# A second attention with plain row maxima only, another order of TensorE's work, and outputs turned by TensorE

## The edit

The table of key sums and differences goes, with its arithmetic, stores and loads. All maxima are plain reductions, but for the first 22 items of the first group, where sums and differences are made by accumulating two matmuls in PSUM from the keys and their negated upper half. TensorE's order is now score fill, maxima fill, other work, values. ScalarE copies the raw outputs from PSUM, TensorE turns them, VectorE scales them out of PSUM, and TensorE turns them again ahead of a projection with one matmul a tile. The next batch's states, queries and keys are made in the third group of a batch instead of the second, and GpSimd scales the inputs of three batches during the first group.

```diff
-        LEAD = 24
-        ABS = (2, 5, 8, 11, 14)
+        LEAD = 22
-        TOPS1_AT, TOPS0_AT = 11, 27
-        TURN1_AT, INVERT1_AT, SCALED1_AT, TURN0_AT, SCALED0_AT = 2, 4, 12, 18, 24
-        HELD = {TURN1_AT: (), TURN1_AT + 1: (0, 1), TURN0_AT: (), TURN0_AT + 1: (16, 17)}
-        PROJECT_AT, LAST_PROJECT_AT = (14, 20), 26
-        HS_AT, QK_AT, LV_AT = (0, 3), (6, 9), 14
+        TOPS_AT, OUTPUTS_AT = (28, 12), (20, 4)
+        COPIED_AT = (17, 1)
+        AO_AT, PROJECT_AT, LAST_PROJECT_AT = (7, 22), 14, 25
+        HS_AT, QK_AT, LV_AT = (6, 9), (14, 16), 18
...
+        gap = [a2.take(S).rearrange("p (i c) -> p i c", i=2) for _ in range(2)]
...
 # TensorE
                 def maxima(n, par, m, dst):
                     qt, pr, kh = m // 4, m // 2 % 2, m % 2
-                    k, at = (kpm_rows[par], 1 - kh) if is_abs(n, m) else (k_rows[par], kh)
...
+                    first = is_first(n) and m < LEAD
+                    ends = (k_rows[0][:, 0:HALF], k_rows[0][:, HALF:] if kh else k_minus) if first else \
+                        (k_rows[par][:, kh * HALF:(kh + 1) * HALF],)
+                    for e, k in enumerate(ends):
+                        for i in range(2):
...
+                def turn_outputs(n, h):
+                    pe.wait_ge(raw_copied, 2 * n + h + 1)
+                    for x in range(2):
+                        last = nc.tensor.transpose(SPARE[:, x * P:(x + 1) * P], out_heads[h][:, x * P:(x + 1) * P],
+                                                   ident[:, :])
+                    last.then_inc(out_turned, 1)
...
                         scores(par, u, slot(gi, u, 0))
+                        g, m = divmod(LEAD + u, ITEMS)
+                        if not (last and g):
...
+                            maxima(n + g, (par + g) % 2, m, slot(gi, u, 1))
+                        spare(b, gi, u, last)
                         if u >= 2:
-                            for v in HELD.get(u, (u - 2,)):
-                                values(n, par, v)
+                            values(n, par, u - 2)
                         elif at_least(n, 1):
                             values(n - 1, 1 - par, ITEMS + u - 2)
-                        spare(b, gi, u, last)
...
-                        maxima(n + g, (par + g) % 2, m, slot(gi, u, 1))
 # ScalarE
                     for u in range(ITEMS):
                         exp(n, u, slot(gi, u, 0))
-                        g, m = divmod(LEAD + u, ITEMS)
-                        if not (last and g) and is_gap(n + g, m):
-                            difference(n + g, m, slot(gi, u, 1), sum_before(n + g, m))
+                        if u == COPIED_AT[1] and at_least(n, 1):
+                            copy_outputs(n - 1, 1)
+                        if u == COPIED_AT[0]:
+                            copy_outputs(n, 0)
...
+                    nc.scalar.copy(out_heads[h], OT[:, h * HALF // 2:(h + 1) * HALF // 2]).then_inc(raw_copied, 1)
 # VectorE, before the groups
-                inputs(dve, 1)
...
-                nc.vector.tensor_tensor(kpm[KROWS, 0:HALF], k[:, 0:HALF], k[:, HALF:], ALU.add)
-                nc.vector.tensor_tensor(kpm[KROWS, HALF:], k[:, 0:HALF], k[:, HALF:], ALU.subtract).then_inc(kpm_ready, 1)
...
-                inputs(dve, 2)
-                inputs(dve, 3)
...
 # VectorE, in the groups
-                    if not is_abs(n, m):
+                    if not (is_first(n) and m < LEAD):
                         dve.wait_ge(mx_done, ITEMS * n + m + 1)
                         nc.vector.tensor_reduce(half_tops[:, kh, qt, 2 * pr:2 * pr + 2],
                                                 src.rearrange("p (i c) -> p i c", i=2), AX.X, ALU.max).then_inc(top_done, 1)
...
+                def normalise(b, gi, h):
+                    k = 2 * number(b, gi) + h + 1
+                    dve.wait_ge(out_turned, k)
+                    v = SPARE[:, 0:HALF // 2].rearrange("p (c r) -> p c r", r=ROWS)
+                    nc.vector.reciprocal(out_rden, v[:, :, 2 * KD:2 * KD + 2]).then_inc(out_inverted, 1)
...
+                    nc.vector.tensor_tensor(o, v, r, ALU.mult).then_inc(out_scaled, 1)
 # GpSimd
+                    if is_first(n):
+                        for first in range(1, B):
+                            pool_inputs(first)
```

More of the change, by code:

```diff
@@ L86, in build @@
     out_dram = out.rearrange("b (t p) d -> p (b t) d", p=P)
-    q_dram, k_dram, kpm_dram = (nc.dram_tensor(f"latent_{name}", (B, GROUPS, ROWS, GH, S), BF16, kind="Internal").ap()
-                                for name in ("q", "k", "kpm"))
+    q_dram, k_dram = (nc.dram_tensor(f"latent_{name}", (B, GROUPS, ROWS, GH, S), BF16, kind="Internal").ap()
+                                for name in ("q", "k"))
     with ExitStack() as ctx:
@@ L679, in _ @@
                 act.wait_ge(rows_filled, 2)
-                for dram, first in ((q_dram, zero_rows), (k_dram, minus_rows), (kpm_dram, zero_rows)):
+                for dram, first in ((q_dram, zero_rows), (k_dram, minus_rows)):
                     for rows, src in ((slice(0, TOPROWS), first), (slice(TOPROWS + PRODUCTS * KD, ROWS), zero_rows)):
@@ L887, in build @@
         lat_vals = a2.take(NT * LAT).rearrange("p (t c) -> p t c", t=NT)
-        q_rows, k_rows, kpm_rows = ([a2.take(S // 2, BF16) for _ in range(2)] for _ in range(3))
+        q_rows, k_rows = ([a2.take(S // 2, BF16) for _ in range(2)] for _ in range(2))
+        k_minus = a2.take(HALF // 2, BF16)
         v_cols = [a2.take(T * GH * ROWS).rearrange("p (t j c) -> p t j c", t=T, j=GH) for _ in range(2)]
[L890 to L893, removed]
+        ow_rows = a2.take(D)
+        out_heads = [a2.take(HALF // 2) for _ in range(2)]
+        out_rden = a2.take(2 * HALF // 2 // ROWS).rearrange("p (c a) -> p c a", a=2)
+        ao = a2.take(T * LAT).rearrange("p (h t g r) -> p h t g r", h=2, t=GH, g=GROUPS)
+        aoT = a2.take(HALF)
         half_tops = a2.take(2 * T * GH).rearrange("p (k t j) -> p k t j", k=2, t=T)
@@ L897, in build @@
         top_parts = a2.take(T * P // 2, BF16).rearrange("p (t j r) -> p t j r", t=T, j=GH)
-        gap = a2.take(S).rearrange("p (i c) -> p i c", i=2)
+        gap = [a2.take(S).rearrange("p (i c) -> p i c", i=2) for _ in range(2)]
         e_probs = [a2.take(S) for _ in range(4)]
         hsT, hs_now = a2.take(S), a2.take(S)
-        qk, qk_rest, kpm, kpm_rest = (a2.take(S) for _ in range(4))
+        qk, qk_rest = a2.take(S), a2.take(S)
         qk_part = [a2.take(S // 2, BF16) for _ in range(PARTS)]
-        kpm_part = [a2.take(S // 2, BF16) for _ in range(PARTS)]
         LEFT = NT - NORMED
@@ L958, in is_first @@
             return isinstance(n, int) and n == 0
[L960 to L972, removed]
-        def tops_by(n, m):
[L976 to L984, removed]
+        def tops_by(n, m):
+            if is_first(n) and m < LEAD:
+                return m // 2 + 1
+            return ITEMS * n + m + 1 - LEAD // 2
         def batch_tiles(v, b, first, count):
@@ L1045, in load_ow @@
                 def load_ow():
[L1046 to L1051, removed]
+                    for g in range(GROUPS):
+                        for parity in range(2):
+                            for a in range(2):
+                                at, row = 16 * g + 8 * parity + 4 * a, 16 * g + 8 * a + 4 * parity
+                                sp.dma_start(ow_rows[at:at + KD, :], o_w[row:row + KD, :]).then_inc(ow_in, 16)
                 def group(b, gi, last=False):
@@ L1068, in group @@
                         sp.wait_ge(parts_out, 16 * STORES * GROUPS)
-                    if prepares(b) and gi == 0:
+                    if prepares(b) and gi == 1:
                         wait_apart(sp, hs_ready, b + 2)
@@ L1074, in group @@
                                      ).then_inc(states_in, 16)
-                    if prepares(b) and gi in (1, 2):
-                        for c in ((0,), (1, 2))[gi - 1]:
+                    if prepares(b) and gi == 2:
+                        for c in range(PARTS):
                             for g in range(GROUPS):
                                 store_part(b + 1, g, c)
-                            for g in range(GROUPS):
-                                store_kpm(b + 1, g, c)
                     if isinstance(b, int) and b == B - 1 and gi == 1:
@@ L1099, in _, with turn_states @@
             def _(pe):
-                def turn_states(src, h, dst):
-                    for t in range(GH):
+                def turn_states(src, h, dst, two):
+                    for t in range(2 * two, 2 * two + 2):
                         last = nc.tensor.transpose(dst[:, t * P:(t + 1) * P], src[:, GH * h + t, :], ident[:, :])
-                    last.then_inc(hsT_ps, 1)
+                    if two == 1:
+                        last.then_inc(hsT_ps, 1)
                 def queries_keys(h, dst):
@@ L1143, in maxima @@
                     qt, pr, kh = m // 4, m // 2 % 2, m % 2
```

(139 more changed lines are left out.)

210 lines of the change are left out of this document (64 added, 146 removed).

## The computation

```python
x = x + layernorm(attn1(layernorm(x)))   # 16 heads of 64, causal; states 4 x 1024 x 128
# then a latent attention and a mixture of experts:
Q = (hs @ q_w + q_b)[..., first 4 of each head's 8]   # 16 heads, 4 wide
K = hs @ k_w + k_b                                    # 16 heads, 4 wide
V = hs @ v_w + v_b
attn = softmax(Q K^T / 2)                             # 1024 x 1024 for each head and batch
ao = concat(attn @ V) padded from 64 to 128
mla_out = ao @ o_w + o_b
moe = sum over top 2 of 8 experts of combine * (gelu(mla_out @ w1 + b1) @ w2 + b2)
x = x + layernorm(hs + 0.3 * moe)                     # hs = layernorm(x)
```

## Where the time went without the edit

| what | value |
|---|---|
| three runs | 1906.33, 1903.35, 1904.30 us; median 1904.3 |
| the profiled execution | 1917.99 us, its span 1916.3 us |
| TensorE busy | 1651.5 us, 86% of the span |
| VectorE busy | 1397.3 us, 73% |
| ScalarE busy | 1273.9 us, 66% |
| GpSimd busy | 392.5 us, 20% |
| mean granted TensorE clock | 0.931 |
| exponentials of the second attention (line 1298) | 512, from 917.4 to 1683.3 us, mean 1028 ns |
| absolute values (line 1305) | 88, mean 1023 ns |

### One profiled run, no edit

The page is one execution under the profiler, slowest core; times in us unless marked ns, Lnnn a source line. Parts: engine busy times, 40 slices in busy tenths (PEclk is TensorE's granted clock), DMA queues, the critical chain, the costliest instruction groups (busy, mean ns, idle before and its releaser), DMA issues. The chain is left out here.

```text
span 1916.3 us, 40640 instructions
## 1 busy us (share of the span) xinstructions
PE 1651.5 (86%) x14982; PEld 732.3 (38%) x14982; DVE 1397.3 (73%) x2330; ACT 1273.9 (66%) x1224; POOL 392.5 (20%) x532
## 2 busy tenths in 40 slices
PE   1499999999999999963788898888888988889995
PEld 1244444444444444431222232223322232266774
DVE  5067777888888888886677777776777677547888
ACT  4276666666666666633777777776777678855776
POOL 4011212333333333322022002200120111120004
PEclk8599999999999999975899999997998799989998
DMA  4411000000000000005011001100110010000001
GB/s 116 91 49 38 35 34 35 35 34 34 34 35 35 34 34 34 3 2 117 1 42 43 18 29 43 43 18 30 42 43 17 18 40 18 2 14 9 15 11 44
DMA packets 54106, 65.64 MB, mean 34 GB/s; under 512 B 11189, under 2 KB 36309, under 8 KB 53975
## 3 DMA queue, kind: packets, MB, share of 16 engines
q1 hardware_dynamic: 51328, 59.00, 10.5%
q10 hardware_dynamic: 2646, 4.90, 1.3%
HBM read 19.30 MB, written 14.68 MB: 18 GB/s over the span
## 5 line engine op out<-in xcount | busy, mean ns | idle before, releaser
L1298 ACT ACTIVATE arena<-psum 128x1024 f32<-128x1024 f32 x512 | 517.2, 1028 | 180.5 <-PE psum L1120 171.2
L1497 DVE TENSOR_REDUCE arena<-psum 128x2 f32<-128x1024 f32 x336 | 406.1, 1221 | 97.8 <-PE psum L1147 95.5
L642 ACT ACTIVATE arena<-psum 128x2048 f32<-128x2048 f32 (+1 forms) x160 | 273.5, 1709 | 232.5 <-PE psum L527 229.8
L1135 PE MATMUL psum<-arena 128*32 128x256 f32 x4096 | 345.4, 418 | 1.4
L697 POOL TENSOR_SCALAR_AFFINE_SELECT arena<-arena 128x512 f32<-128x512 f32 (+1 forms) x160 | 169.5, 1076 | 592.3 <-ACT arena L642 592.3
L544 PE MATMUL psum<-arena,hs 128*64 128x512 f32 (+3 forms) x1536 | 283.0, 496 | 2.7 <-POOL arena L697 2.2
L1120 PE MATMUL psum<-arena 32*128 32x512 bf16 x1024 | 207.4, 403 | 88.8 <-DVE arena L1497 52.7
L1147 PE MATMUL psum<-arena 32*128 32x512 bf16 x1024 | 209.9, 411 | 35.9 <-DMA arena<-latent_kpm 13.2
L527 PE MATMUL psum<-arena 64*128 64x512 f16 (+3 forms) x2304 | 216.3, 325 | 4.9 <-DVE arena L732 3.6
L732 DVE TENSOR_TENSOR arena<-arena 128x1024 f16<-128x1024 f32 x64 | 78.4, 1225 | 180.0 <-ACT arena L621 180.0
L1504 DVE CUSTOM_DVE_ANT_0 arena<-psum,arena 128x512 f32<-128x512 f32 x176 | 114.6, 689 | 109.9 <-PE psum L1147 94.5
(11 more groups left out here) (211 smaller groups left out, 2268.4 us busy)
## 6 DMA issues: line engine op xcount, KB each, us to landing
arena<-arena SPq DMA_DIRECT2D x32, 512.0 KB, 3.0
arena<-arena SPq DMA_DIRECT2D x48, 128.0 KB, 2.3
arena<-latent_q SPq DMA_DIRECT2D x64, 64.0 KB, 2.0
arena<-latent_k SPq DMA_DIRECT2D x64, 64.0 KB, 2.0
arena<-latent_kpm SPq DMA_DIRECT2D x64, 64.0 KB, 2.0
arena<-arena SPq DMA_DIRECT2D x32, 96.0 KB, 2.6
X<-in_L_attn_states SPq DMA_DIRECT2D x4, 512.0 KB, 12.7
arena<-arena SPq DMA_DIRECT2D x32, 64.0 KB, 1.8
```

What stands on the lines that cost most here:

```text
L642: nc.scalar.activation(probs[g], SC[:, :, 0:WIDTH[g]], ACT.Exp, scale=DH ** -0.5).then_inc(exp_done, 1)
L1135: last = nc.tensor.matmul(OT[ROWS * c:ROWS * (c + 1), h * HALF // 2:(h + 1) * HALF // 2], v_cols[par][:, kt, 2 * pr + i, :], e_probs[u % 4 ...
L1298: nc.scalar.activation(e_probs[u % 4], src, ACT.Exp, scale=KD ** -0.5).then_inc(e_done, 1)
L1497: nc.vector.tensor_reduce(half_tops[:, kh, qt, 2 * pr:2 * pr + 2], src.rearrange("p (i c) -> p i c", i=2), AX.X, ALU.max).then_inc(top_don ...
```

## Timing with the edit

| | before | after |
|---|---|---|
| median | 1905.3 us (1903.35 to 1913.37, 4 runs) | 1794.2 us (1792.4 to 1805.83, 4 runs) |
| profiled execution, its span | 1917.99, 1916.3 us | 1805.83, 1803.8 us |
| mean granted clock | 0.931 | 0.947 |

Both profiled executions took about 12 us more than the median of their kernel, so their spans compare fairly with each other, but less well with the profiles of the experiments, most of which lie near their medians. All medians and ratios go by runs in the faster of the chip's two states; one run in the slower, of the kernel with the addition moved alone, took 2167.5 us at a granted clock of 0.811.

What follows compares the result with a forecast made beforehand. VectorE was taken to become the limit of the second attention. From 1904.3 us, 58 less there, 14 less ahead of its exponentials and 2 more at the end gave 1834.3 us; predicted 1834, range 1804 to 1868.

Steps and rivals of the forecast that it cites:

- the ring of three PSUM slots: Second attention: each fill waits for the read three fills back, with eight value matmuls (0.64 us) between score and maxima fills.
- VectorE would become the limit: Second attention: with both slots filled before the values, VectorE sets the pace, about 1.33 us an item with disturbances.
- 32 x 1.221 us a group: Second attention: VectorE's plain reductions in each group of 32 items, 39.1 us, instead of 27 and five paired sums.
- the deduction: Second attention: 65 us less over 16 groups, taken as 58 since the last group has few maxima left.
- 42.5 us at full clock: Second attention: length of one group of 32 items after the change, at about 1.33 us an item.
- 1.3 us for half clock: Second attention: added to each group for TensorE at half clock behind a loop's turn, giving 43.8 us a group.
- The lead-in: Stretch of 57 us ahead of the second attention's exponentials: 14 us less from dropped table work, less input scaling, another buffer.
- the second buffer for absolute values: Ahead of the second attention's exponentials: lets ScalarE run ahead of VectorE's paired sums; part of 14 us less.
- the table's arithmetic and stores: Ahead of the second attention's exponentials: dropping this work on key sums and differences was part of 14 us less.
- The end: Very end of the kernel: the longer chain through TensorE twice gives back 2 us.
- The way in which it was to end slower: Second attention: half clock for most of it, 49.9 us a group, 1924 us in all; chance of slower 0.05.

## Afterwards

### Why the prediction was wrong: right in the main cause, short by a stage that it never summed

The main cause of the measured 111 us (1905.3 to 1794.2 us, ratio 0.9416) is the second attention, 71.7 us shorter in the trace, and it takes two edits together. TensorE now fills both PSUM slots of an item before the eight value matmuls, and all maxima are plain reductions by VectorE. On the kernel before, the order alone took 23.6 us off, plain maxima alone 13, both 66.7. Some of that goes with a higher granted clock. Where single runs with about the same mean clock are set side by side, the order alone is worth 16 to 25 us, plain maxima alone 2 to 7, and both, by an estimate from fifteen runs of the kernel before (1.2 us for each 0.001 of clock), 55.

**What limits the item, and what the change does to it.** The prediction said that an item hung on the ring of three PSUM slots with the values in the way, and that VectorE would become the limit. This held in the main. VectorE went from 72% to 88% busy in the stretch. With the old order put back into the changed kernel its reductions waited 109.6 us for fills instead of 57.7, and the kernel lost 52 us. A stretch of the changed kernel at full clock shows the working order, score fill (L1083), maxima fill (L1113), values (L1098), with four reductions (L1464) back to back:
```profile
1101.91 4.61 DVE L1464 TENSOR_REDUCE arena<-psum 128x2 f32<-128x1024 f32 x4
1102.10 0.39 PE L1083 MATMUL psum<-arena 32*128 32x512 bf16 x2
1102.32 0.39 PE L1113 MATMUL psum<-arena 32*128 32x512 bf16 x2
...
1102.64 0.64 PE L1098 MATMUL psum<-arena 128*32 128x256 f32 x8
1103.21 0.39 PE L1083 MATMUL psum<-arena 32*128 32x512 bf16 x2
1103.61 0.39 PE L1113 MATMUL psum<-arena 32*128 32x512 bf16 x2
```
Each maxima fill ends (1102.71 and 1104.00) before the next reduction begins, so VectorE goes from one to the next. The four take 4.61 us, and one alone 1.22: they start 1.13 us apart, so the forecast's 32 x 1.221 us a group was 3 us too much where they stand back to back. The prediction did not see that the two parts need each other. With fills first and the pairs kept, VectorE waited 131.9 us for ScalarE's absolute values; with plain maxima and the values in between, it waited 90.1 us for fills.

**The size of that stage.** The forecast took a group from 47.9 to 43.8 us, 65 us over 16 groups, and kept 58 because the last group has few maxima. Measured were 71.7. The exponentials of the last group, before and then after:
```profile
L1298 ACT ACTIVATE arena<-psum x32: 1020/1026/1101, 1646.0 to 1683.3; 128x1024 f32<-128x1024 f32 x32
```
```profile
L1290 ACT ACTIVATE arena<-psum x32: 1017/1024/1092, 1534.5 to 1571.0; 128x1024 f32<-128x1024 f32 x32
```
The last group gained 0.8 us (37.3 to 36.5), so the reason for the deduction was right. The base was wrong: 47.9 us is the mean of all 16 groups before, and the short last one is already in it. The other 15 took 48.6 us each (917.4 to 1646.0) and take 43.8 (876.8 to 1534.5), 70.9 us less in all. So the term is mis-sized by 13.7 us (58 against 71.7), though 43.8 us a group came out to the digit. That is in part luck, since it was made up of 42.5 us at full clock and 1.3 us for half clock, while the second batch, all at full clock, took 44.5 us a group. Groups differ: here are the third group of that batch, in which the next batch's states, queries and keys are made, and the third of the last batch, in which nothing is made ahead.
```profile
1135.30:1183.00 47.70, 44.67 (x426) 14.49 (x424) 40.25 (x42) 34.81 (x38) 8.76 (x14) 1.00 0.22 46
1494.60:1534.50 39.90, 39.51 (x398) 11.65 (x398) 38.85 (x41) 33.08 (x34) 9.60 (x12) 1.00 0.05 15
```
Both are at full clock, and the first takes 7.8 us more. No run left that work out alone.

**The step that failed: the first attention was left out of the sum.** The change also moves one addition of VectorE ahead of the normalisation of a tile, in the first attention (the cut of the diff does not show it), and the prediction gives it no term. TensorE had waited 21.2 us there, 20 times about 1 us, for just that addition, because it reads the PSUM banks that the next projection writes. Afterwards it waited 4.6 us, and the stage went from 741.8 to 724.5 us. With that move alone on the kernel before, the stage took 724.6 us; with it undone in the changed kernel, 740.4 us, and the kernel was 19 us slower. With this term the forecast would have been 1817 us in place of 1834.3, and its range, moved by as much (1787 to 1851 us), would have held the measured 1794.2. The 13.7 us above would have done it too; this is the larger miss, and the one that had no term at all.

**The lead-in.** The forecast for the stretch ahead of the first exponential of the second attention was 14 us less, measured 17.6 in the stretch and 1.3 ahead of it. Filling and reading the leading items went from 37 us for 24 items to 22 us for 22. Before:
```profile
880.00:917.00 37.00, 14.54 (x56) 2.74 (x58) 21.20 (x66) 12.30 (x12) 4.88 (x11) 0.50 0.49 111
```
After:
```profile
855.00:877.00 22.00, 18.66 (x98) 4.09 (x90) 15.25 (x55) 11.40 (x12) 5.29 (x12) 0.50 0.42 114
```
VectorE is busy 69% in place of 57% of it, at half clock in both. Before, ScalarE waited for VectorE's sums ahead of its absolute values, the last figures of this row being the us in total, the times and the longest:
```profile
ACT arena L1305 <- DVE arena L1504: 21.8, 11, 4.8
```
After, ScalarE never waits for VectorE's sums in that stretch. That is what the second buffer for absolute values was forecast to do, but no run took that buffer away alone. Of the table's arithmetic and stores, also in that forecast, little shows: from the first transposition to the first such fill it is 22.9 us before and 20.6 after.

**The end.** Forecast 2 us more, as the last outputs go through TensorE twice; from the last exponential to the end it is 232.8 us against 233.0. The term is nothing.

**The start.** The changed kernel's first exponential comes 4.4 us earlier. In the profiles of the five kernels that still have the table of key sums and differences it starts at 84.4 to 88.8 us; in the three without, at 79.3 to 83.3 us. That points to the table, whose transfers run in that stretch, but no run removed them alone, and kernels that do the same there differ by 4 us, so it is not shown.

**The clock.** The way in which it was to end slower was more half clock from the denser order. The opposite came: the granted clock in the second attention rose from 0.94 to 0.97. It is a companion more than the cause: with plain maxima alone it was 0.99 and the stretch took 737 us, with both edits 0.99 and 688 us. What it is worth is seen where the code of the second attention is the same and only the addition in the first was moved: 0.94 and 765.9 us against 0.95 and 758.3 us in the kernel before, 0.97 and 694.2 us against 0.98 and 688.9 us in the changed one. One such step is 5.3 to 7.6 us, so I estimate from the three steps that 16 to 23 us of the 71.7 go with the rise from 0.94 to 0.97. Whole runs of the same clock say much the same: at 0.947 the changed kernel took 1805.8 us and the kernel before 1899.9 and 1901.7 us, so 94 to 96 of the 111 us are there without the clock. Why it rose is not shown.

The Trainium skill, TensorE: Matmul & The Clock Gate, in the section on a second HAM failure mode, tells of a kernel whose cycling through PSUM banks left TensorE small idle times and made its clock change back and forth. The trace before agrees in that the clock changes within this stage (0.81 and 1.00 in neighbouring stretches). It does not bear out that idle time of TensorE sets the clock: with plain maxima alone TensorE was busy 88% of the stretch, as before (650.83 of 737 us, 676.68 of 767), and was granted 0.99 in place of 0.94. The Trainium skill, Perfetto Trace Analysis, Identifying the Most-Contended Engine, says that matmul busy share is a poor measure of distance from the limit, while VectorE's is a fair one. This case agrees: after the change TensorE was busy 666.11 of 694 us, 96%, yet the weight loads of its score fills waited 86.3 us for VectorE's reductions. VectorE's share told the limit: it is 97% in the group of 39.9 us above.

**A smaller gain in the kernel before.** With the addition moved alone the first attention was 17.2 us shorter, yet the kernel only 9.5 us faster (ratio 0.995, 0.9927 to 0.9974), while in the changed kernel the same move was worth 19 us. The difference goes with the clock: that kernel was granted 0.931 to 0.941, the kernel before beside it 0.937 to 0.949, and at 0.941 they took 1889.7 and 1906.1 us, 16 us apart. Why its clock was lower stays open.

### What to carry to other kernels

Where readers on two engines share a ring of PSUM slots, give TensorE's order to the fills first and let its long work that frees no slot run while the readers read; then see whether a scheme that balanced the two readers still pays, since it may now be what holds. Give every hunk of a diff a look at the waits of its own stage: a wait of 1 us that comes 20 times, named in the profile with its line, was a sixth of this result. When one group of many is short, take it out of the mean before you say what the others gain; else it is counted twice. And compare runs of like clock: here 0.012 of it was worth 17 us, as much as the moved addition.

### What the runs showed of the hardware that I had not expected

The granted clock did not fall with denser work: it was lowest, 0.94, in the slowest second attention, and 0.99 in kernels at 737 and at 688 us, so it does not order the times. Two copies of the same code in that stage, with only the earlier stage changed, were granted 0.94 and 0.95 and differ by 7.6 us in length. Over a whole run of one kernel on one chip, 0.937 and 0.949 were 1911.1 and 1893.9 us. And VectorE's reductions of 128x1024, each 1.22 us long in the profile, started 1.13 us apart where they stood back to back.
